# Decoder layer with routed experts: one cast rewritten, set-up spread, orders redrawn, 18 expert slots placed between the last attention stages

## The edit

- `shift` writes the rounded part by `tensor_scalar` (times 2, times 0.5) instead of `tensor_copy`.
- Set-up: the first products wait for the query-key-value weights alone. Constants and small loads are issued by ScalarE's queue. The other four weights are split during the first scores of pair 0, and the pad rows are written then too.
- The order tables are drawn anew in a few places, and the drain has a written list of its own for each engine (`PE_TAIL`, `ACT_TAIL`, ...).
- A first table of 18 slots is made from the counts after 14 pairs (whole blocks of 256 rows only). Those slots are placed in the drain, between the stages of the last two pairs. A second table, after all pairs, gives the other slots, less what the first consumed.
- 71 slots run in place of 72. `up` and `down` share three banks in turn. Three blocks of pad rows are written behind each list, after pair 14 and before the rows of pair 15 are sent. Buffers are laid out anew, so that the slots' rows share memory with the self-attention's rows and not with the residuals.

```diff
+USED = SLOTS - 1
+EARLY = 18
+EARLY_PAIRS = 14
...
+PE_TAIL = [
+    ("pv", (0, 1), 15), ("rank", 0, 13), ("z", (1, 1), 15), ("sx", 1, 14), ("nbxT", 0, 14), ("ctx_T", 0, 15),
+    ("proj", 0, 15), ("pv", (1, 0), 15), ("pv", (1, 1), 15), ("zx", 0, 14), ("nbxT", 1, 14), ("proj", 1, 15),
+    ("zx", 1, 14), ("pvx", 0, 14), ("pvx", 1, 14), ("wo", 0, 14), ("vx", 0, 15), ("wo", 1, 14), ("rT", 0, None),
+    ("rT", 1, None), ("x1_T", 0, 15), ("x2_T", 0, 14), ("x1_T", 1, 15), ("x2_T", 1, 14), ("kx", 0, 15),
+    ("lgT", 0, 14), ("qx", 0, 15), ("logits", 0, 14), ("up", 0, None), ("sx", 0, 15), ("rT", 2, None),
+    ("up", 1, None), ("down", 0, None), ("rank", 0, 14), ("rT", 3, None), ("sx", 1, 15), ("nbxT", 0, 15),
+    ("up", 2, None), ("down", 1, None), ("rT", 4, None), ("zx", 0, 15), ("up", 3, None), ("nbxT", 1, 15),
+    ("down", 2, None), ("zx", 1, 15), ("pvx", 0, 15), ("rT", 5, None), ("pvx", 1, 15), ("wo", 0, 15), ("up", 4, None),
+    ("wo", 1, 15), ("down", 3, None), ("rT", 6, None), ("up", 5, None), ("x2_T", 0, 15), ("x2_T", 1, 15),
+    ("down", 4, None), ("lgT", 0, 15), ("rT", 7, None), ("logits", 0, 15), ("up", 6, None), ("down", 5, None),
+    ("rT", 8, None), ("up", 7, None), ("rank", 0, 15), ("down", 6, None), ("rT", 9, None), ("up", 8, None),
+    ("down", 7, None), ("rT", 10, None), ("up", 9, None), ("down", 8, None), ("rT", 11, None), ("up", 10, None),
+    ("down", 9, None), ("rT", 12, None), ("up", 11, None), ("down", 10, None), ("rT", 13, None), ("up", 12, None),
+    ("down", 11, None), ("rT", 14, None), ("up", 13, None), ("down", 12, None), ("rT", 15, None), ("up", 14, None),
...
 SP_ORDER = [
-    (1, "ctxload", 0), (2, "maskload", 0), (0, "xload", 0),
+    (2, "ctxload", 0), (2, "maskload", 0), (0, "xload", 0),
+SP_TAIL = [
+    ("ctxload", 0, 13), ("maskload", 0, 13), ("xload", 0, 15), ("ctxload", 0, 14), ("maskload", 0, 14),
+    ("ctxload", 0, 15), ("w2load", 0, None), ("load", 0, None), ("load", 1, None), ("load", 2, None),
+    ("load", 3, None), ("load", 4, None), ("load", 5, None), ("maskload", 0, 15), ("padrows", 0, None),
+    ("load", 6, None), ("load", 7, None), ("load", 8, None), ("load", 9, None), ("load", 10, None),
+    ("load", 11, None), ("load", 12, None), ("load", 13, None), ("load", 14, None), ("load", 15, None),
+    ("load", 16, None), ("load", 17, None),
+]
...
+        self_rows = sb("self_rows", [P, RING * T * W])
+        bx = self_rows[:, :].rearrange("p (n t c) -> p n t c", n=RING, t=T)
+        x_tm, xb, v_sb = [self_rows[:, k * TT * D:(k + 1) * TT * D].rearrange("p (i c) -> p i c", i=TT) for k in range(3)]
...
+            for name, arg, p in tail:
+                if p is None:
+                    b_stages[name](arg)
+                else:
+                    stages[name](p, arg)
+
+
+        def at_slot(stage):
+            return lambda n: stage(n // RING, n % RING)
 
         def b_passes(engine, stages):
-            def step(g, s, has=lambda k: True):
-                for k, stage in enumerate(stages):
-                    if stage is not None and has(k):
-                        stage(g if s >= k else g - 1, (s - k) % RING)
-            for s in range(RING):
-                step(0, s, lambda k: s >= k)
-            for s in range(RING):
-                step(1, s)
-            with engine.Fori(2, SLOTS // RING) as i:
+            with engine.Fori(EARLY // RING, SLOTS // RING - 1) as i:
                 for s in range(RING):
                     for k, stage in enumerate(stages):
                         if stage is not None:
                             stage(i if s >= k else i - 1, (s - k) % RING)
-            for s in range(RING - 1):
-                step(SLOTS // RING, s, lambda k: s < k)
+            for n in range(SLOTS - RING, USED + 2):
+                for k, stage in enumerate(stages):
+                    if stage is not None and n - k < USED:
+                        stage((n - k) // RING, (n - k) % RING)
...
+            def write_pads(_):
+                sp.wait_ge(tab_pad_ready, 1)
+                sp.wait_ge(pads_ready, 1)
+                for e in range(E):
+                    row = sp.value_load(tab_pad[0:1, e:e + 1], min_val=0, max_val=E * CAP - 3 * ROWS)
+                    sp.dma_start(lists[bass.ds(row, 3 * ROWS), :].rearrange("(n p t) c -> p n (t c)", n=3, t=T),
+                                 pads[:, e, :, :].rearrange("p t c -> p (t c)").unsqueeze(1).broadcast_to([P, 3, T * W]))\
+                      .then_inc(pads_written, 16)
...
+            def early_rows(n):
+                if n == 0:
+                    sp.wait_ge(ln1_var, PAIRS * NB)
+                    sp.wait_ge(rows_sent, 16 * TT * TOPK * EARLY_PAIRS)
+                    sp.wait_ge(table_ready, 2)
+                if n >= RING:
+                    sp.wait_ge(bempty[4 + n % 2], (n - RING) // 2 + 2)
+                load_rows(n, n % RING)
...
+            act.dma_start(const[:, :], consts).then_inc(const_loaded, 16)
+            act.dma_start(b_cols[:, :], b_qkv.rearrange("(j p) -> p j", p=P), allow_slow_non_contiguous=True)\
+               .then_inc(first_loaded, 16)
+            act.dma_start(bproj[:, :], b_proj.partition_broadcast(P)).then_inc(first_loaded, 16)
+            for c in range(C):
+                act.dma_start(router_sb[:, c, 0:E], router_w[:, c * P:(c + 1) * P].rearrange("e p -> p e"),
+                              allow_slow_non_contiguous=True).then_inc(first_loaded, 16)
...
+            dve.wait_ge(qkv_loaded, 16)
             raw_q = raw_weights[0].rearrange("p (c e) -> p c e", c=C)[:, :, 0:D]
             nc.vector.tensor_scalar(raw_q, raw_q, SELF_SCALE, None, ALU.mult).then_inc(raw_scaled, 1)
-
             dve.wait_ge(raw_scaled, 1)
-            dve.wait_ge(weights_loaded, 16 * WEIGHT_DMAS)
-            for w, hl in zip(raw_weights, split_weights):
-                nc.vector.tensor_copy(hl[:, 0, :], w).then_inc(heads_ready, 1)
-            for i, (w, hl) in enumerate(zip(raw_weights, split_weights)):
-                dve.wait_ge(heads_ready, i + 1)
-                nc.vector.tensor_tensor(hl[:, 1, :], w, hl[:, 0, :], ALU.subtract).then_inc(zeros_ready, 1)
-            dve.wait_ge(bias_product, 1)
-            nc.vector.tensor_tensor(bproj[:, :], bank(("oT", 0))[:, 0:D], bproj[:, :], ALU.add).then_inc(zeros_ready, 1)
...
+            def weight_rest(arg):
+                n = SPLIT_AT[arg]
+                dve.wait_ge(weight_head, list(SPLIT_AT).index(arg) + 1)
+                nc.vector.tensor_tensor(split_weights[n][:, 1, :], raw_weights[n], split_weights[n][:, 0, :],
+                                        ALU.subtract).then_inc(zeros_ready, 1)
+
+            def setup_end():
+                dve.wait_ge(zeros_ready, SETUP_STEPS)
+                dve.wait_ge(bias_added, 1)
+                nc.vector.memset(chalf[:, :], -0.5).then_inc(setup_done, 1)
...
                 for t in range(T):
-                    last = nc.vector.tensor_copy(parts[:, t, :, 0:G], nb[:, t, :].rearrange("p (g r) -> p r g", g=G))
+                    last = nc.vector.tensor_scalar(parts[:, t, :, 0:G], nb[:, t, :].rearrange("p (g r) -> p r g", g=G),
+                                                   2.0, 0.5, ALU.mult, ALU.mult)
...
+            def early_tables(_):
+                dve.wait_ge(*read_out(("rank", 0), EARLY_PAIRS - 1))
+                then(nc.vector.tensor_tensor(count[:, :], list_end[:, :], list_at, ALU.subtract))
+                then(nc.vector.tensor_copy(count_i[:, :], count[:, :]))
+                then(nc.vector.tensor_scalar(ntile_i[:, :], count_i[:, :], ROWS.bit_length() - 1, None, ALU.logical_shift_right))
+                then(nc.vector.tensor_copy(ntile[:, :], ntile_i[:, :]))
+                then(nc.vector.tensor_scalar(skip_rows[:, :], ntile[:, :], float(-ROWS), float(CAP), ALU.mult, ALU.add))
+                tables(early_work[:, :], 0, EARLY, 0)
+                then(nc.vector.memset(consumed[:, E:E + 1], 0.0))
+                then(nc.vector.tensor_tensor(consumed[:, 0:E], ntile[:, :], tile_end[:, :], ALU.subtract))
+                then(nc.vector.tensor_scalar(consumed[:, 0:E], consumed[:, 0:E], float(EARLY), 0.0, ALU.add, ALU.max))
+                then(nc.vector.tensor_tensor(consumed[:, 0:E], consumed[:, 0:E], ntile[:, :], ALU.min))
...
-                    mm = split_mm(psum[2 + s % 2][:, f * ROWS:(f + 1) * ROWS],
+                    mm = split_mm(psum[2 + s % 3][:, f * ROWS:(f + 1) * ROWS],
```

More of the change, by code:

```diff
@@ L64 @@
     [0, P, P, E, E, SLOTS, TT * TOPK, E * T, E * T, G, C])
-FIRST_PASSES, LAST_PASSES = 4, 3
+FIRST_PASSES = 4
 PE_ORDER = [
@@ L402, in freed, with passes @@
             return emptied[BANK_OF[use]], 1
-        def passes(engine, order, stages, loop_end=PAIRS):
+        def passes(engine, order, tail, stages, b_stages, loop_end=PAIRS):
             def one(i, n=None):
@@ L499, in load_mask, with load_w2 @@
                              mask_pairs[bass.ds(p + 1, 1)].rearrange("q p b f -> p (q b) f")).then_inc(mask_loaded, 16)
```

(59 more changed lines are left out.)

275 lines of the change are left out of this document (175 added, 100 removed), and 36 rows, old and new, of tables (ACT_ORDER, ACT_TAIL, DVE_ORDER, DVE_TAIL).

## What the kernel has to compute

```python
qkv = x @ w_qkv + b_qkv                                   # 8 heads of 32
attn = softmax(q @ k.T * 32 ** -0.5)
x = layernorm(x + (attn @ v) @ w_proj + b_proj)
attn = softmax(where(mask, (x @ Wq) @ (ctx @ Wk).T * 64 ** -0.5, -inf))   # 4 heads of 64
x = layernorm(x + (attn @ (ctx @ Wv)) @ Wo)
probs = softmax(x_flat @ router_w.T)
weights, indices = top_k(probs, 2)
hidden = relu(einsum('nc,ecf->nef', x_flat, w1))          # 8 experts, 256 wide
out_all = einsum('nef,efc->nec', hidden, w2)
x = layernorm(x + sum(out_all[chosen] * weights))
```

## Where the time went without the edit

| | us |
|---|---|
| median of 3 runs (lowest, highest) | 1305.73 (1304.57, 1306.37) |
| the profiled execution: its time, its span | 1305.22, 1303.4 |
| TensorE busy, weight loads busy | 1061.7 (81%), 882.3 (68%) |
| VectorE busy | 939.9 (72%) |
| ScalarE busy | 836.3 (64%) |
| GpSimd busy | 427.2 (33%) |

### One profiled run, no edit

One profiled execution on the slowest core, in us unless ns is written; L12 is line 12 of the kernel. 1 busy time (PEld: TensorE's weight loads), 2 busy tenths in 40 slices (PEclk: granted clock), 3 DMA queues, 4 the chain that ended last, 5 costly groups with the idle time before them and its releaser, 6 DMA issues.

```text
span 1303.4 us, 34085 instructions
## 1 busy us (share of the span) xinstructions
PE 1061.7 (81%) x11012; PEld 882.3 (68%) x11013; DVE 939.9 (72%) x2583; ACT 836.3 (64%) x2539; POOL 427.2 (33%) x420
## 2 busy tenths in 40 slices
PE   2468999899998999989999899997719999999300
PEld 2456777687776877768777687775509999999300
DVE  5354877868778777786877868776457888888555
ACT  0466787786877868778687786865315555555245
POOL 0001122323223232232222322223243555555555
PEclk9687999998989989999898998989758999999755
DMA  8000010101001011010110101102035555555597
GB/s 243 4 9 18 28 36 25 60 14 46 34 24 51 16 49 34 24 58 17 42 34 24 58 16 42 34 10 98 33 106 139 163 162 162 162 162 162 192 371 259
DMA packets 60146, 104.80 MB, mean 80 GB/s; under 512 B 14272, under 2 KB 23232, under 8 KB 60096
## 3 DMA queue, kind: packets, MB, share of 16 engines
q1 hardware_dynamic: 47040, 68.36, 18.1%
q0 software_dynamic: 13056, 35.80, 7.5%
HBM read 55.74 MB, written 48.40 MB: 80 GB/s over the span
## 4 chain that ended last, share of the span: by engine, by line
PE 64%; ACT 15%; issue 8%; DVE 7%; POOL 3%; DMA 2%; SPq 1%; DVEq 0%; ACTq 0%; POOLq 0%
PE bank L571 41%; ACT bank L921 9%; PE bank L616 3%; PE bank L646 3%; PE bank L753 3%; ACT bank L972 3%; PE bank L856 2%; PE bank L677 2%; PE bank L641 2%; DVE sb_nmax L1108 2%; ACT sb_w L935 2%; PE bank L798 2%; POOL sb_pads L1465 1%; PE bank L745 1%; DVE sb_nmaxx L1194 1%
## 5 line engine op out<-in xcount | busy, mean ns | idle before, releaser
L921 ACT ACTIVATE bank<-bank,sb_nmax 128x256 f32<-128x256 f32 x512 | 231.7, 464 | 59.0 <-DVE sb_nmax L1108 59.0
L571 PE MATMUL bank<-sb_split_area 128*128 128x256 f32 (+1 forms) x1344 | 262.9, 354 | 2.5 <-DVE sb_split_area L1078 1.4
L571 PEld LDWEIGHTS bank<-sb_split_area 128*128 128x128 f32 x1344 | 219.1, 209 | 40.5 <-issue 12.9
L1442 POOL DMA_INDIRECT expert_rows<-sb_x,sb_place x128 | 130.2, 1018 | 263.7 <-DVE sb_place L1293 227.2
L1424 POOL TENSOR_TENSOR sb_rstd<-sb_var_eps,sb_minus_half 128x2 f32<-128x2 f32 x64 | 50.3, 786 | 409.7 <-DVE sb_var_eps L1154 409.7
L1454 POOL DMA_INDIRECT expert_results<-sb_w,sb_bdest x144 | 139.3, 967 | 110.9 <-DVE sb_w L1361 85.7
L1108 DVE TENSOR_REDUCE sb_nmax<-bank 128x2 f32<-128x512 f32 x256 | 158.7, 682 | 7.5 <-PE bank L616 6.0
L935 ACT ACTIVATE sb_w<-bank 128x512 f32<-128x512 f32 x256 | 133.7, 632 | 38.3 <-PE bank L646 38.3
L571 PE MATMUL bank<-sb_split_area,sb_qk_area 128*128 128x256 f32 x864 | 119.5, 288 | 1.2 <-DVE sb_qk_area L1347 1.2
L571 PE MATMUL bank<-sb_split_area,sb_bhT 128*128 x864 | 115.1, 282 | 0.1
L921 ACT ACTIVATION_READ_ACCUMULATOR bank<-bank,sb_nmax 128x1 f32 x512 | 114.5, 224 | 0.0
(11 more groups left out here) (171 smaller groups left out, 2205.5 us busy)
## 6 DMA issues: line engine op xcount, KB each, us to landing
sb_bx<-expert_rows SPq DMA_DIRECT2D x72, 258.0 KB, 2.9
sb_w<-expert_results SPq DMA_DIRECT2D x32, 512.0 KB, 5.9
sb_x_tm<-in_x SPq DMA_DIRECT2D x16, 512.0 KB, 3.4
out<-sb_pads SPq DMA_DIRECT2D x16, 512.0 KB, 6.2
sb_w<-in_L_ffn_w SPq DMA_DIRECT2D x2, 2048.0 KB, 9.0
sb_ctx_tm<-in_ctx SPq DMA_DIRECT2D x16, 240.0 KB, 3.1
expert_results<-sb_w,sb_bdest POOLq DMA_INDIRECT x144
expert_rows<-sb_pads SPq DMA_DIRECT2D x1, 2064.0 KB, 10.0
```

The source lines that it names most:

```text
L571: mm = pe.matmul(dst, lhs(a, c), rhs(b, c), start=(c == 0 and a == b), stop=(c == C - 1 and a == 1))
L921: last = nc.scalar.activation(ps[:, t * S:(t + 1) * S], ps[:, t * S:(t + 1) * S], ACT.Exp, bias=nmax[:, b, t, h:h + 1], accum_out=esum[:, ...
L1442: pool.indirect_dma_start(lists, bass.IndirectOffsetOnAxis(ap=place[:, i, k:k + 1], axis=0), x2[:, k, i, :], None).then_inc(rows_sent, 16)
```

## Measured

The edit saved 1.5% of the run time.

The kernel takes 1285.07 us after the change (median of 4 executions, 1284.8 to 1285.77), against 1305.15 measured beside it before (median of 4): a ratio of 0.9851, 95% interval 0.9832 to 0.9869. That is 20.1 us faster. The forecast was 1231 us. Two executions of kernels in the experiments, of 4180.67 and 1730.59 us, lie far off the others of their kernels and enter no reading.

The account below looks back on a forecast made before the run. The prediction took TensorE to be busy for most of a loop pass and to bound the slots. From 1305.7 us it took 33 (passes), 7 (set-up) and 35 (drain and slots), giving about 1231 us, range 1208 to 1262.

Parts of the forecast that it names:

- the new orders: Order tables of the loop passes: may add or take a little, with no size given.
- the form of the shift's rounded part: Loop pass, at the shift: copy waits for GpSimd, tensor_scalar does not; about 2.2 us in some 15 passes, about 33 us.
- a stop of 2.23 us ahead of the copy's last part: Chain of waits in the loop pass: one stop right before the cast's last part, once a pass, on the path.
- its row sends: Loop pass: GpSimd is sending rows during the stop, and the copy form was taken to wait for it.
- The set-up: Start of the kernel: first product some 9 us sooner, splits among the first scores giving back 2; gain 7 us.
- 9 were forecast: Set-up: with only the first weights split ahead, the first product comes some 9 us sooner.
- The splits among the first scores: Set-up work moved into the first scores: expected to give back 2 us of the gain.
- The splits ahead of the end of set-up: Set-up before the change: 5.3 us of splits, with a 6.79 us router load, ahead of its end at 23.8 us.
- The drain: Drain and early slots: 135 us together against 167, and 3 more from the slot left out; gain 35 us.
- The stretch of drain and 18 slots: Drain with early slots: estimated at 135 us together, with waits of stages in order, against 108 + 59 = 167.
- its own terms, 62.0 and 59: TensorE in the drain: busy 62.0 us already, eighteen slots bring 59 us; the forecast put the total near 115.
- pad rows as a risk: Drain, slower case: pad rows hold up slot loads on the same queue; one of several causes for ending near 1315 us.

## Looking back

### Why the prediction was wrong

The change made the kernel 20.1 us faster, 1305.15 to 1285.07, where 1231 us was forecast. The outcome has three parts, cut at the same landmarks of the two traces: expert slots run inside the drain of the attention pipeline (-18.0 us), GpSimd's x + bias addition moved ahead of a small operation in its loop pass (-17.0 us), and a set-up that starts sooner but delays the second pair (+15.2 us). The end gives 0.6.

**Direction: right.** The largest single source of the gain, the drain, was named. That the passes gained too was luck as far as the forecast goes: the move that brought it was one of the new orders, of which the forecast said only that they may add or take a little.

**The step that failed outright: the form of the shift's rounded part.** The prediction saw an 8-column copy with a mean of 717 ns a pass, one like it written with tensor_scalar at 168, and put the difference, 2.2 us a pass and 33 us in all, to the form. It read the chain of waits as a stop of 2.23 us ahead of the copy's last part; that is the time in which the copy itself ran (797.69 to 800.13 us). With the copy form put back alone the kernel took 1286.25 us: no difference that the runs can tell. The comparison was between two instructions at different places of the pass, and the place is what counts. GpSimd's addition of 2.35 us runs at the shift, and the VectorE instruction that meets it ends with it. After the change that was the subtraction one step ahead (1.88 us, against 0.18 elsewhere), and the stop of TensorE stayed at 1.92 of 2.40 us. With only the addition's old place put back, tensor_scalar itself stretched (two of them 2.45 us), the pass went back from 52.77 to 54.61 us and the kernel to 1308.99. With the addition cut to 194 ns the kernel took 1243.39 us. The prediction had GpSimd as the party waited for, but took its row sends for the work in question and one form of instruction for immune; neither holds. SBUF — State Buffer, a page of the Trainium skill, states in its section Who interferes with whom that copy, cast and tensor_scalar can all contend with GpSimd over a shared port pair, when their operands meet its conditions, and that an instruction with two SBUF inputs contends with a GpSimd instruction that reads SBUF. The traces agree: at its longest the cast took 2.39 us, tensor_scalar 2.39 and the two-input subtraction 2.06. The row maxima, whose input is a PSUM bank, met an addition only in the kernel with the early x load: four of them ran beside it and took 682 to 693 ns, as elsewhere.

**What the passes did gain, 17 us, came by the clock.** With the new order the addition begins 0.50 us ahead of the subtraction, where it began 0.21 us behind it. TensorE's stop shrank by 0.48 us, and the time at half clock behind it, in most passes, from 6.8 to 3.4 us, which at half speed is 1.7 us of work. Over all the passes the clock was at half for 44.4 us instead of 78.5, and TensorE's busy time fell by 13.8 us for the same matmuls; its idle time fell by 3.2. With the addition's old place put back the clock was at half for 78.5 us again. The length of a stop does not fix the time behind it: two of the stops of 2.4 us before the change were followed by only 3.4 us at half. TensorE: Matmul & The Clock Gate, a page of the Trainium skill, describes this in its section HAM oscillation: a loop whose stop lowers the clock pays again on each round. The trace agrees: granted clock 0.94 over a pass before, 0.97 after, 1.00 with the small addition.

**The set-up had the wrong sign: -7 forecast, +15.2 measured.** The first row maximum does come 7.3 us sooner, and the first product 7.4 where 9 were forecast; VectorE still waits for the router's load ahead of it. But the forecast followed the first product only, and not what else waits for the end of set-up, which moved from 23.8 to 68.6 us. GpSimd's first addition waits for it, then the second pair's x load, which is issued behind a 2 MB store and a 2 MB load released by the same event and lands 14.17 us later; TensorE waits 8.1 us for it, and ScalarE behind TensorE over the same time. With the x load issued ahead of the two and the addition freed of that wait, the kernel took 1269.26 us, 15.8 less, and the first ranking came at 177.1 us (178.5 before the change, 193.7 after). Of the 16.2 us that this gave back between the first row maximum and the first ranking, 9.7 are idle time of TensorE and 6.5 are the same products at a higher clock. The splits among the first scores were mis-sized as well: with the fill of the pad rows that moved there too, they cost 5.5 us by the first shift product, where 2 were forecast. That is read from the traces and no run took it out. (The splits ahead of the end of set-up, put at 5.3 us, are 5.7 us of the chain before.)

**The drain was mis-sized: 35 forecast, 18.0 measured.** Its mechanism held. With the early slots moved behind the attention stages the kernel took 1297.22 us, 12.2 more. The stretch of drain and 18 slots took 149.0 us, not 135. TensorE's work in it was 119.3 us, where the forecast put 115, although its own terms, 62.0 and 59, add to 121. Its idle time was 29.7 us where 20 were allowed. Part of that was shown: pad rows ahead of a slot's load cost about 3.5 us, measured by issuing them in three groups (1281.52 us). The forecast had the pad rows as a risk and gave them no price. The rest is read from the chain of waits and was not tested: two tables of tiny instructions, 5.4 and 7 us, stand in VectorE's order between steps that TensorE waits for, and the last pair's row sends delay the results' sends by 6.2 us.

### What to carry to other kernels

Before an operation is rewritten because one like it is faster elsewhere in the trace, look at the timeline for what ran on the other engines while it was slow: an instruction that ends at the same instant as another engine's long one is a collision, and it will catch whatever stands there next. When a barrier is moved later, list all that waits for it, transfers above all, and put the transfer that the next stage needs ahead of the bulk that the same event releases. A stop of TensorE has to be priced with the time at half clock behind it: here it was worth more than the stop that was saved, in the passes (13.8 us against 3.2), and two thirds as much in the set-up (6.5 against 9.7).

### What the runs showed of the hardware that was not expected

- VectorE instructions of 8 or 16 columns took up to 2.4 us while GpSimd ran one 128 x 1024 addition of 2.35 us, in copy, tensor_scalar and two-input form alike. The addition itself kept 2342 to 2365 ns in all 16 passes after.
- A stop of TensorE as short as 1.92 us in a pass of 52.8 us lowered the clock to the 1.2 GHz level in nearly every pass, for 3.4 us as a rule. Behind stops of 2.4 us it stayed there for 6.8 us mostly, but for 3.4 us twice, and with the copy form back it stayed there for 6.8 us behind two of the short stops. So equal stops did not cost the same. In the passes shown, the clock had already fallen when TensorE came back from the longer stop, and fell only 1.9 us after it was at work again in the shorter.
- Four row maxima, 128 x 512 from a PSUM bank, ran beside the same addition in the kernel with the early x load and kept their 682 to 693 ns.
- The share of the pass that this one collision held was 2.9 of 52.8 us with the better order, and 4.7 of 54.6 with the old one (passes of 49.91, 52.77 and 54.61 us).
